# A graph layer and a slice-attention mixer: nine ring slots in the first reading, two held blocks, x normalised as scale and shift

## What was changed

- The ring has nine slots in the first reading: four more lie in a tile `late`, and the ring goes back to five slots for the second.
- `late` is where the mixer's turned weights lived. They are now turned in row blocks 0 and 1, copied by ScalarE to free parts of the support tile, stored to DRAM, and brought back in one transfer when the first reading is over.
- `HELD = (0, 2)`: in row blocks 0 and 2 the block right of the diagonal is turned in the first reading and held in SBUF until its columns' degrees are known; it isn't read a second time. The second reading has 26 blocks (52 units) in place of 28 (56).
- TensorE's order in the first reading is built by `TensorOrder`, which keeps a unit waiting behind the next.
- Of x for the first layer, statistics are taken at piece 14 of a row block and the scaling done at piece 17.
- For the slice tiles ScalarE computes xn = x1 * rstd + shift, with shift = -mean * rstd from VectorE; before, VectorE subtracted and multiplied. The transposed tile has two buffers (two banks and two sets of xnT).
- Tiles are put behind half units: TensorE runs a tile's work after 4 or after 8 of a unit's matmuls.
- The softmax weights are stored to DRAM by SyncE's queue; before, GpSimd's queue stored the first 56 of 64.

```diff
 SLOTS = 5
+MORE = 4
 TURNED = 3
-HELD = ()
+HELD = (0, 2)
...
 class Ring:
...
+        self.slots, self.start = SLOTS + MORE, 0
+
+    def shorten(self):
+        self.slots, self.start = SLOTS, self.n
 
     def piece(self, kind, K, h, r, J, unit):
-        slot = self.n % SLOTS
+        slot = (self.n - self.start) % self.slots
...
+class TensorOrder:
+    def __init__(self):
+        self.items, self.waiting, self.m = [], [], 0
+
+    def matmul(self, u, w):
+        self.items.append(("matmul", u, w))
+        if w == NW - 1:
+            u.m = self.m
+            self.m += 1
+
+    def contract(self):
+        u = self.waiting.pop(0)
+        for w in range(NW):
+            self.matmul(u, w)
+
+    def free(self, u):
+        while u is not None and u.m is None:
+            self.contract()
...
     for K in range(blocks):
...
-        for item in sums[:2] + spread(below + keep, sums[2:]) + [("C", h, K) for h in range(2)]:
+        for item in sums[:LEAD] + spread(keep + below, sums[LEAD:]) + [("C", h, K) for h in range(2)]:
...
+            order.free(u.buf_before)
+            if J < K:
+                order.waiting.append(u)
+                order.waiting += carried
+                carried = []
+            elif J == K:
+                diagonal.append(u)
+            while len(order.waiting) > 1:
+                order.contract()
         first.append(row)
+        order.degrees(K, weights)
+        if held_before:
+            order.waiting += held_before
+            while order.waiting:
+                order.contract()
+        carried = diagonal
+        held_before = held
+    ring.shorten()
...
-    tile_steps = [[] for _ in range(U2)]
+    tile_steps = [[] for _ in range(2 * U2)]
     for k in range(IN_STEP):
-        tile_steps[STEP0 + k * (U2 - STEP0) // IN_STEP].append(k)
+        tile_steps[2 * STEP0 + k * 2 * (U2 - STEP0) // IN_STEP].append(k)
...
+        late = sb("late", [P, LATE_SIZE])
+        late_dram = nc.dram_tensor("late_dram", [P, LATE_SIZE], F32, kind="Internal").ap()
-        kept = store[:, 5 * NW * D:5 * NW * D + 2 * NW * HB].rearrange("p (h w n) -> p h w n", h=2, w=NW)
+        kept = store[:, 6 * NW * D:6 * NW * D + 2 * NW * HB].rearrange("p (h w n) -> p h w n", h=2, w=NW)
+        def slot_of(p):
+            if p.slot < SLOTS:
+                return raw[:, p.slot, :]
+            return late[:, (p.slot - SLOTS) * UP * WC:(p.slot - SLOTS + 1) * UP * WC]
...
+            def store_w(u):
+                k, dst = units[u][2], units[u][3]
+                sp.wait_ge(c_copied, u + 2)
+                sp.dma_start(dst, w_out[u % 4].rearrange("p (t k) -> p t k", t=T4)[:, :, 0:k]).then_inc(w_stored[u % 4], 16)
...
+            sp.wait_ge(piece_v, n1)
+            sp.wait_ge(piece_a, n1)
+            sp.dma_start(late[:, 0:W_SIZE], late_dram[:, 0:W_SIZE]).then_inc(w_back, 16)
+            work = [(last_unit[f - 2] + 3, 0, f) for f in range(2, FB)]
+            work += [(j // 2 + 5, 1, k) for j in range(2 * U2) for k in tile_steps[j]]
+            for _, kind, k in sorted(work):
+                if kind == 0:
+                    load_x(k)
+                elif k < LATE:
+                    store_sw(k)
...
             for i, (_, u, _) in enumerate(second_plan):
-                while True:
-                    o = next(order)
-                    if u.J == NB - 1 or o.J == o.K:
-                        wait_step(pe, deg_v, "scaled", NB - 1)
-                    contract(o)
-                    if o is u:
+                for _, v, w in order:
+                    matmul(v, w)
+                    if v is u and w == NW // 2 - 1:
+                        for k in tile_steps[2 * i]:
+                            slice_step(k)
+                    if v is u and w == NW - 1:
                         break
...
-                for k in tile_steps[i]:
+                for k in tile_steps[2 * i + 1]:
                     slice_step(k)
...
+            def normalised(q):
+                if q < TILES:
+                    act.wait_ge(shift_done, q // T4 + 1)
+                    if q >= XN:
+                        act.wait_ge(tt_done, q - XN + 1)
+                    act.activation(xn[:, q % XN, :], x1[:, q, :], ACT.Identity, scale=rstd[:, q:q + 1],
+                                   bias=shift[:, q:q + 1]).then_inc(xa_done, 1)
...
-                    dve.tensor_scalar(xn[:, q % XN, :], src, mean, inv, ALU.subtract, ALU.mult).then_inc(xa_done, 1)
...
-                    if q < LATE:
-                        pool.dma_start(sw_dram[q * P:(q + 1) * P, :], sw[:, q % 2, :]).then_inc(sw_out[q % 2], 16)
```

More of the change, by code:

```diff
@@ L24 @@
 SLOTS = 5
+MORE = 4
 TURNED = 3
-HELD = ()
+HELD = (0, 2)
+LEAD = 2
+WEIGHTS = 17
+W_FROM = 9
+STORED = 13
 AHEAD_OF_LAST = 2
@@ L86, in piece @@
         p = Piece(self.n, slot, self.held.get(slot), count[slot], kind, K, h, r, J, unit)
-        self.held[slot] = self.n
+        self.held[slot] = p
         self.n += 1
@@ L91, in unit, with degrees, take @@
     def unit(self, u):
-        pieces = [self.piece("C", u.K, u.h, r, u.J, u) for r in range(2)]
-        u.ready = pieces[-1].n + 1
-        return u, pieces
+        u.pieces = [self.piece("C", u.K, u.h, r, u.J, u) for r in range(2)]
+        u.ready = u.pieces[-1].n + 1
+        return u, u.pieces
+class TensorOrder:
[13 more added lines that the diff above has]
+            self.contract()
+    def degrees(self, K, weights):
+        self.items.append(("degrees", K, weights))
 def plan_readings(blocks, ring):
-    first, second, order = [], [], []
+    first, second, order = [], [], TensorOrder()
     buf_user, seq = {}, 0
-    held = {}
+    carried = []
+    held_before = []
+    weights = 0
+    def take(u, buf):
+        u.buf = buf
+        u.buf_before = buf_user.get(buf)
+        buf_user[buf] = u
     for K in range(blocks):
-        skip = K + 1 if K in HELD else K
         last = K + 1 if K in HELD else K
-        sums = [("N", h, r, J) for J in range(skip + 1, blocks) for h in range(2) for r in range(2)]
+        sums = [("N", h, r, J) for J in range(last + 1, blocks) for h in range(2) for r in range(2)]
         below = [("C", h, J) for J in range(K) for h in range(2)]
         keep = [("H", h, K + 1) for h in range(2)] if K in HELD else []
-        row, diagonal = [], []
-        for item in sums[:2] + spread(below + keep, sums[2:]) + [("C", h, K) for h in range(2)]:
+        row, diagonal, held = [], [], []
+        for item in sums[:LEAD] + spread(keep + below, sums[LEAD:]) + [("C", h, K) for h in range(2)]:
+            if K <= 1:
+                while weights < WEIGHTS and W_FROM + 2 * weights < ring.n:
+                    order.items.append(("weight", weights, K - 1))
+                    weights += 1
             if item[0] == "N":
@@ L119, in plan_readings @@
             if kind == "H":
-                u.buf = ("held", h)
-                held.setdefault(K, []).append(u)
+                take(u, ("held", h))
+                held.append(u)
             else:
-                u.buf = ("turned", seq % TURNED)
+                take(u, ("turned", seq % TURNED))
                 seq += 1
[L125 to L130, removed]
-        first.append(row)
[L132 to L143, removed]
+            order.free(u.buf_before)
+            if J < K:
+                order.waiting.append(u)
+                order.waiting += carried
+                carried = []
+            elif J == K:
+                diagonal.append(u)
+            while len(order.waiting) > 1:
+                order.contract()
+        first.append(row)
+        order.degrees(K, weights)
[6 more added lines that the diff above has]
+    ring.shorten()
     for f in range(2, 2 * blocks):
@@ L147, in plan_readings @@
         for J in range(start, blocks):
-            u = Unit(I, h, J, J == start, J == blocks - 1, (f + 2) % 4)
+            u = Unit(I, h, J, J == start, J == blocks - 1, (f - 2) % 3)
+            i = len(second)
             second.append((f, *ring.unit(u)))
[L150 to L153, removed]
+            take(u, ("turned", (i + seq) % 2))
             if i == 1:
[L155 to L162, removed]
+                order.waiting += carried
+            order.waiting.append(u)
+            while order.waiting:
+                order.contract()
+    return first, second, order, diagonal[-1].m + 1
 def row_units(row):
@@ L251, in gnn_slice_ffn @@
         ones = sb("ones", [P, 1])
-        junk = sb("junk", [P, WC])
+        junk = nat[:, 0:2, :].rearrange("p a d -> p (a d)")
         same_r = sb("same_r", [P, Q])
+        half = sb("half", [P, 1])
         group = sb("group", [P, AG])
@@ L293, in gnn_slice_ffn @@
         sw_dram = nc.dram_tensor("sw_dram", [N, HG], F32, kind="Internal").ap()
-        a_in = [sem(f"a_in{i}") for i in range(SLOTS)]
-        g_in = [sem(f"g_in{i}") for i in range(SLOTS)]
+        a_in = [sem(f"a_in{i}") for i in range(SLOTS + MORE)]
+        g_in = [sem(f"g_in{i}") for i in range(SLOTS + MORE)]
```

(135 more changed lines are left out.)

290 lines of the change are left out of this document (146 added, 144 removed).

## The program it belongs to

```python
def _L0_gnn_ref(x, adj, W):
    A_hat = adj + jnp.eye(adj.shape[0])
    d_inv_sqrt = jnp.sum(A_hat, axis=1) ** (-0.5)
    A_norm = d_inv_sqrt[:, None] * A_hat * d_inv_sqrt[None, :]
    return jax.nn.relu(A_norm @ (x @ W.T))

def _L0_ffn_ref(x, ...):                        # H = 8 heads, P = 64, G = 64 slices
    fx = (x @ W_fx.T + b_fx)...                  # by head
    xm = (x @ W_x.T + b_x)...
    sw = softmax((xm @ W_slice.T + b_slice) / temp)
    st = einsum('bhnc,bhng->bhgc', fx, sw) / (sw.sum(2) + 1e-05)[..., None]
    ot = _hydra(st, ...)                         # a small mixer on 64 slice tokens, with its own weights
    out = einsum('bhgc,bhng->bhnc', ot, sw)...
    return out @ out_w.T + out_b

x = x + _L0_gnn_ref(_layernorm(x), adj, W)
x = x + _L0_ffn_ref(_layernorm(x)[None], ...)[0]
```

## Where the time went without the edit

| | value |
|---|---|
| device time, median of 3 | 1654.49 us (1654.16 to 1659.63) |
| the profiled execution, its own time | 1655.15 us |
| its span | 1653.0 us |
| mean granted TensorE clock | 0.887 of full speed |
| busy: PE (TensorE) | 1219.0 us, 74% of the span |
| busy: DVE (VectorE) | 1189.4 us, 72% |
| busy: POOL (GpSimd) | 946.2 us, 57% |
| busy: ACT (ScalarE) | 679.2 us, 41% |
| HBM read / written | 415.69 MB / 20.97 MB |

### One profiled run, no edit

The page is one execution under the profiler, slowest core; times in us unless marked ns, Lnnn a source line. Parts: engine busy times, 40 slices in busy tenths (PEclk is TensorE's granted clock), DMA queues, the critical chain, the costliest instruction groups (busy, mean ns, idle before and its releaser), DMA issues.

```text
span 1653.0 us, 13935 instructions
## 1 busy us (share of the span) xinstructions
PE 1219.0 (74%) x3170; PEld 589.4 (36%) x3170; DVE 1189.4 (72%) x1702; ACT 679.2 (41%) x2897; POOL 946.2 (57%) x1266
## 2 busy tenths in 40 slices
PE   1005243477587598598899789898898989896698
PEld 1002021233233243343344344444444444442454
DVE  4566575766867888798699579786868768675644
ACT  2444444544544555455555013433333333335111
POOL 1022312434536465577487558999999899875001
PEclk9998667778799699799899899999999999998589
DMA  8999999999999999999799768887888788794455
GB/s 281 410 313 327 328 316 317 312 300 339 316 293 321 304 294 312 293 290 292 211 292 292 220 196 240 245 248 238 267 251 247 231 250 251 224 265 118 91 134 146
DMA packets 240435, 438.68 MB, mean 265 GB/s; under 512 B 88264, under 2 KB 138568, under 8 KB 240352
## 3 DMA queue, kind: packets, MB, share of 16 engines
q0 software_dynamic: 153472, 288.45, 59.5%
q1 hardware_dynamic: 86880, 149.35, 27.5%
HBM read 415.69 MB, written 20.97 MB: 264 GB/s over the span
## 4 chain that ended last, share of the span: by engine, by line
PE 38%; DVE 22%; DMA 22%; POOL 10%; issue 5%; ACT 2%; SPq 1%; DVEq 0%; ACTq 0%; POOLq 0%
PE acc L608 25%; DMA raw<-in_adj 22%; DVE turned L953 9%; POOL raw L1383 8%; PE acc L808 4%; DVE part_c L973 3%; PE bank_ab L695 3%; DVE part_n L959 2%; DVE raw L969 1%; DVE store L992 1%; ACT bank_ab L831 1%; PE bank_c L688 1%; PE bank_c L690 1%; PE bank_c L689 1%; DVE turned L1157 1%
## 5 line engine op out<-in xcount | busy, mean ns | idle before, releaser
L1383 POOL DMA_DIRECT2D raw<-in_adj x1024 | 726.4, 716 | 506.9 <-DVE part_n L959 232.3
L608 PE MATMUL acc<-turned,store 128*128 128x512 f32 x2048 | 942.4, 618 | 91.0 <-DVE turned L953 79.8
L953 DVE STREAM_TRANSPOSE turned<-raw 128x2048 f32<-128x2048 f32 x256 | 583.9, 2297 | 135.4 <-PE acc L608 128.9
L608 PEld LDWEIGHTS acc<-turned,store 128*128 128x128 f32 x2048 | 405.6, 200 | 605.7 <-issue 522.8
L831 ACT ACTIVATE bank_ab<-raw 128x256 f32<-128x256 f32 x576 | 213.9, 371 | 266.6 <-DMA raw<-in_adj 183.2
L885 ACT ACTIVATE turned<-turned,neg_mx 128x64 f32<-128x64 f32 x512 | 170.6, 336 | 190.0 <-POOL turned L1429 189.6
L973 DVE TENSOR_REDUCE part_c<-raw 128x3 f32<-128x768 f32 x144 | 135.6, 942 | 92.4 <-DMA raw<-in_adj 91.3
L959 DVE TENSOR_REDUCE part_n<-raw 128x1 f32<-128x1024 f32 x112 | 132.2, 1208 | 76.5 <-DMA raw<-in_adj 76.5
L825 ACT ACTIVATE bank_ab<-raw 128x1024 f32<-128x1024 f32 x112 | 114.8, 1025 | 93.0 <-DMA raw<-in_adj 88.5
L638 PE MATMUL bank_d<-mid,row_st 128*128 128x4 f32 x32 | 8.1, 359 | 178.7 <-DVE nat L1023 178.7
L831 ACT ACTIVATION_READ_ACCUMULATOR bank_ab<-raw 128x1 f32 x576 | 107.5, 187 | 0.0
(11 more groups left out here) (220 smaller groups left out, 926.3 us busy)
## 6 DMA issues: line engine op xcount, KB each, us to landing
raw<-in_adj POOLq DMA_DIRECT2D x1024, 256.0 KB, 6.3
raw<-in_adj SPq DMA_DIRECT2D x112, 1024.0 KB, 9.6
raw<-sw_dram SPq DMA_DIRECT2D x64, 256.0 KB, 6.9
sw_dram<-turned POOLq DMA_DIRECT2D x56, 256.0 KB, 4.6
store<-in_x SPq DMA_DIRECT2D x32, 128.0 KB, 5.8
x_in<-in_x SPq DMA_DIRECT2D x16, 256.0 KB, 4.3
out_x<-turned POOLq DMA_DIRECT2D x16, 256.0 KB, 4.4
x_in<-in_L_ffn_hy_in_w SPq DMA_DIRECT2D x9, 256.0 KB, 4.8
```

The source lines that it names most:

```text
L608: ins = pe.matmul(acc[b][:, :], sup[:, u.J * NW + w, :], columns(u)[:, w, :], start=(u.first and w == 0), stop=(u.last and w == NW - 1), s ...
L953: dve.transpose(columns(u)[:, :, p.r * PR:(p.r + 1) * PR].rearrange("p w (u q) -> p u w q", q=Q), raw[:, p.slot, :].rearrange("p (u w q) - ...
L1383: pool.dma_start(raw[Q * a:Q * (a + 1), p.slot, :], src).then_inc(g_in[p.slot], 16)
```

## Timing with the edit

Slower: a run takes 1.6% more time than it did.

The changed kernel took 1682.49 us (median of 4, 1679.7 to 1686.77) against 1655.42 us of the kernel before (median of 4): a ratio of 1.0161, 95% interval 1.0132 to 1.019. That is 27 us slower, where 43 us less was forecast.

The account below looks back on a forecast made before the run. Transfers were taken to bound the first reading, TensorE the second. With the first about even, 1654.5 - 27.5 (four units) - 15 (TensorE idling) gave 1612 us, range 1588 to 1638.

Parts of the forecast that it names:

- The first reading should end within 10 us of where it did.: First reading, taken as paced by transfers: slot gains and stored weights about even, held blocks' work fitting where engines have room.
- 20 us of waits for weights: First reading, part of the feared slower outcome: TensorE, in its new order, waits 20 us for weights.
- Four more ring slots: First reading's ring: they fill only the DMA share left, some 7% in early windows; likely 10 us, at most 20.
- Storing the weights: First reading: 4 MB of turned weights now stored there cost 13 us at 310 GB/s.
- The second reading: four units less, 27.5 us, and 15 us of TensorE's idling won.: Second reading, TensorE the limit: four of 56 units go at 6.88 us each; 15 us of idling is won too.
- 45 us of work from VectorE and 57 us from GpSimd: Second reading: VectorE loses 45 us of normalising; GpSimd loses 23 us of issues and 34 us of stores.
- Slice tiles behind half units smooth the chain.: Second reading: tiles behind half units smooth the chain from bank to bank, part of the 15 us of idling won.
- strongest way to a slower kernel: First reading: banks freed late, at piece 12 of row blocks 2 and 4, stop the ring; about 1665 us, slower 0.07.

## Looking back

### Why the prediction was wrong

- **The main cause.** The change also reordered TensorE's work in the first reading: the last unit below the diagonal of each row block stands behind that block's degrees, and the two diagonal units behind the next block's first unit. With this order alone put back the kernel took 1621.1 us instead of 1682.5 (before: 1656.3), so the order costs 61 us, more than the 35 us that the other parts gain together. 44.4 us of them are the unit behind the degrees (1638.1 us with that half put back) and 17.0 us the place of the diagonal units.
- **How it costs.** TensorE waits for the degrees, which need VectorE's sums of the whole row block: 14 us of idling at the end of row block 6, with a turned unit at hand. The unit then runs for 8.9 us after the degrees and holds one of three buffers, and VectorE stands for 11.2 us at the next piece. From the degrees to the next row block's first unit it takes 17.4 us, where it took 6.2. Between the two readings TensorE waits another 4.8 us for the scaling of the support, which VectorE does behind that turning. With that half put back TensorE's waits for the degrees in the first reading fell from 170.5 to 100.6 us, and 12.8 of the 44.4 us were won in the second reading, where no unit stood behind the last degrees any more. VectorE's waits for TensorE in the first reading rose from 19.8 to 126.1 us, and the first reading ended at 940.6 us (before: 915.1; with the order put back: 890.4). The Trainium skill says (Trainium Kernel Development and Optimization, section Best Practices) that regular bubbles can mean that SBUF or PSUM ran out, and that the matmul's busy share is no measure of distance from the limit. This trace agrees: VectorE's waits recur in each row block from 2 on for want of a turned buffer, while TensorE's busy share is 73% after and 74% before.
- **"The first reading should end within 10 us of where it did."** This is the step that failed. The first reading ended 25.5 us later, and with the order put back it ends 50.2 us earlier than in the changed kernel. The forecast took the transfers as the pace and gave TensorE room because it was busy for only 45 to 73 us in 100. It put the new order at nothing (it stands only in the worst case, as 20 us of waits for weights), and weighed neither the order in which TensorE takes the units nor how long a unit keeps its buffer. A busy share doesn't show what an engine that idles in front of one instruction holds up.
- **Four more ring slots: 10 us, at most 20, as they could only fill what the DMA share left.** Mis-sized. With the order put back, five slots in place of nine end the first reading 31.2 us later. The DMA share of 0.93 to 1.01 had looked like little room, but it isn't capped at 1: with nine slots and the order put back it stands at 1.02 over the whole first reading at 320 GB/s, before at 0.97 and 307 GB/s. What the slots took up were waits: VectorE's waits for data in the first reading are 163.6 us with five slots and 141.5 us with nine.
- **Storing the weights: 13 us.** Not measured alone. With five slots and the order put back the first reading ends 6.5 us later than before (921.6 against 915.1), which is the sum of all the rest of the change there: the weights' moves, the held blocks and the new places of x's statistics and scaling.
- **The second reading: four units less, 27.5 us, and 15 us of TensorE's idling won.** This failed too. The second reading stayed at 577.9 us, and fell to 566.9 us with the order put back: 11 us, not 42.5. With no block held, and so with the four units in it, it took 587.3 us: without them TensorE was busy for 22.0 us less and idled for 12.6 us more, so they gave 9.4 us. From the kernel before to the one with the order put back (915.1 to 1493.0 us, and 890.4 to 1457.3 us) the adjacency matmuls are busy for 393.0 us instead of 414.9 (21.9 less), TensorE's other work takes 5.1 us more, and its idling goes up from 48.6 to 54.4 us. The wait for VectorE's normalising did go (43.8 us before), but one for VectorE's adding of the logits' bias took its place (33.7 us in the changed kernel). The forecast took 45 us of work from VectorE and 57 us from GpSimd and counted on a smoother chain from it; that took relief of busy time for relief of waits. Before, TensorE waited for nothing of GpSimd's in this stretch, so there was none to win from it. Which part of the rest (the second bank for the transposed tile, the units' three banks in place of four) adds idling was not tried.
- **Slice tiles behind half units smooth the chain.** Right in sign: whole units are 9.9 us slower, and 11.4 us slower with the order put back.
- **The held blocks.** The forecast's strongest way to a slower kernel was the late saving of the held units' banks and full buffers behind them, with stalls of 15 us in each of row blocks 2 and 4 and an end at 1665 us. It is real, smaller, and too narrow: without held blocks these two row blocks are 6.7 and 8.2 us shorter, the first reading 19.2 us, and the kernel took 1669.8 us, 12.7 us less, but 120 us of VectorE's waits for TensorE stayed. Whether holding pays with the order put back wasn't run.

### What to carry to other kernels

Where an engine works from a fixed list, put no ready work behind a wait that another engine ends late: the item that fills the gap belongs ahead of the waiting instruction, because it also frees a buffer that another engine may stand for. When a diff changes the order of instructions, walk through one seam of the stages, asking for each buffer which instruction frees it and what that one stands behind. And price a deeper ring by the waits that it absorbs, not by the room that the DMA share seems to leave.

### What the runs showed of the hardware

The DMA share that the profile gives isn't capped at 1. With nine slots and the order put back it was at 1.05 in windows of 100 us whose rate ran from 293 to 317 GB/s. So 0.93 in an early window and 1.03 in a late one can't be read as a distance from one limit: the rate at one share fell from 340 GB/s at 1.03 (200 to 300 us) to 302 GB/s at 1.05 (600 to 700 us). The two queues differ in what a byte costs. Their bytes in MB and the time of their packets as a share of the 16 engines' time, in the early window and in the late one:

```profile
q1 hardware_dynamic: 6078, 19.72, 56.1%
q0 software_dynamic: 7811, 14.28, 46.7%
...
q0 software_dynamic: 13912, 25.39, 90.4%
q1 hardware_dynamic: 2176, 4.72, 14.1%
```

A MB of GpSimd's queue (q0, which loads the blocks to be turned) took 3.3% and 3.6% of the window, a MB of SyncE's (q1, which loads nearly all the others) 2.8% and 3.0%. GpSimd's part of the bytes grew from 42% to 84%, and the rate fell with it. Whether the queue itself is the reason, or what it reads and where it writes, was not tried.
